# Loads issued within the norms, and a new order of reads and MLP steps in the tick of the local layer

## What was changed

The last norm of a sublayer is now emitted by the next sublayer, which hands it the DMAs to issue (fetch), memsets to do on GpSimd (fill) and the semaphores to clear. The input is loaded in pieces inside the first norm, its copy for the residual is read again from the input, and the output is stored from the last norm. In the long local layer, the mask is staged in another tile, VectorE multiplies a projected group by the tables before ScalarE squares it, the bank is free after the square, VectorE sums the squares of a group one group later, the steps of the MLP stand at the end of their half tick, and the high part of a filled input is taken one quarter later. The diff, cut to its core (the signatures and the same move of loads in the other sublayers are left out):

```diff
-def layernorm(chip, tag, src, dst, gain=None, shift=None, spans=None):
+def fetches(copies, sem):
+
+    return [(t[:], d, sem) for t, d in copies]
+
+
+def layernorm(chip, tag, src, dst, gain=None, shift=None, spans=None, fetch=(), clears=(), ready=None, arrive=None, store=None, fill=None):
...
+        @block.sync
+        def _(sp):
+            for t, d, sem in fetch:
+                sp.dma_start(t, d).then_inc(sem, 16)
+            for sem in clears:
+                sp.sem_clear(sem)
+            if store is not None:
+                for c in range(N):
+                    sp.wait_ge(normed, c + 1)
+                    sp.dma_start(*store(c)).then_inc(stored, 16)
+                sp.wait_ge(stored, 16 * N)
+
+        if fill is not None:
+            @block.gpsimd
+            def _(pool):
+                fill(nc.gpsimd)
+
         @block.tensor
         def _(pe):
+            if ready is not None:
+                pe.wait_ge(*ready)
+
             def average(c):
...
+                if arrive is not None:
+                    pe.wait_ge(arrive[c], 16)
...
-        x0 = nc.dram_tensor(f"{tag}_x0", (P, TOK), F32, kind="Internal").ap()
-        g_in, saved, back_in, joined = [chip.sem(f"{tag}_{n}") for n in ("g_in", "saved", "back_in", "joined")]
-        with nc.Block() as block:
-            @block.sync
-            def _(sp):
-                for t, d in copies:
-                    sp.dma_start(t[:], d).then_inc(g_in, 16)
-                sp.dma_start(x0[:, :], chip.x[:, :]).then_inc(saved, 16)
-                sp.wait_ge(g_in, 16)
-                sp.wait_ge(saved, 16)
-        layernorm(chip, f"{tag}_ln1", chip.x, h, gain=gains[:, 0:1])
-        mamba(chip, f"{tag}", h, 2, 8, True)
+        w, early = load(chip, ctx, [f"{tag}_in_w", f"{tag}_conv_w"])
+        early.append((chip.ident, chip.dram["ident"]))
+        early_in, fixed_in, back_in, joined = [chip.sem(f"{tag}_{n}") for n in ("early_in", "fixed_in", "back_in", "joined")]
+        x_in = [chip.sem(f"{tag}_x_in{c}") for c in range(NCH)]
+        fixed = copies + [(chip.mean_mat, chip.dram["mean_mat"]), (chip.eps, chip.dram["eps"])]
+        x_pieces = [(chip.x[:, tok(c)], chip.dram["xT"][:, tok(c)], x_in[c]) for c in range(NCH)]
+        layernorm(chip, f"{tag}_ln1", chip.x, h, gain=gains[:, 0:1], ready=(fixed_in, 16 * len(fixed)), arrive=x_in,
+                  fetch=fetches(fixed, fixed_in) + x_pieces + fetches(early, early_in))
+        mamba(chip, f"{tag}", h, 2, 8, True, w[f"{tag}_in_w"], w[f"{tag}_conv_w"], early_in, len(early))
         layernorm(chip, f"{tag}_ln2", chip.x, h, gain=gains[:, 1:2])
...
-                sp.dma_start(back[:, :], x0[:, :]).then_inc(back_in, 16)
+                sp.dma_start(back[:, :], chip.dram["xT"][:, :]).then_inc(back_in, 16)
...
-    mamba(chip, tag, chip.x, 1, 64, False)
+    with ExitStack() as ctx:
+        w, early = load(chip, ctx, [f"{tag}_in_w", f"{tag}_conv_w"])
+        early_in = chip.sem(f"{tag}_early_in")
+        chip.norm_before(fetches(early, early_in))
+        mamba(chip, tag, chip.x, 1, 64, False, w[f"{tag}_in_w"], w[f"{tag}_conv_w"], early_in, len(early))
...
+        w, routing = load(chip, ctx, [f"{tag}_{n}" for n in ("router_w", "router_b", "order")])
+        e_w, of_experts = load(chip, ctx, [f"{tag}_{n}" for n in ("gsel", "w1", "w3", "w2")])
+        r_in, e_in = chip.sem(f"{tag}_r_in"), chip.sem(f"{tag}_e_in")
+        chip.norm_before(fetches(routing, r_in) + fetches(of_experts, e_in))
+        router(chip, tag, chip.x, gT, w[f"{tag}_router_w"][:, :], w[f"{tag}_router_b"][:, :], w[f"{tag}_order"], r_in, len(routing), False, None)
+        experts(chip, tag, chip.x, gT, 5, 4, 1, ACT.Silu, e_w, e_in, len(of_experts))
...
+            chip.norm_before(fetches(copies, w_in) + fetches([(index, chip.dram[f"{tag}_index"])], index_in) + fetches(tables, tables_in))
...
+        loads = [(t["tabs"], dram["tabs"])] + [(t[n], dram[n][0]) for n in attn_names] + [(t[n], dram[n]) for n in fixed_names]
+
+        def zeros(pool):
+            pool.memset(t["hb"][:, :, :], 0.0).then_inc(cleared, 1)
+            pool.memset(t["kx"][:, :, :, :], 0.0).then_inc(cleared, 1)
+            for part in ("h_high", "h_low"):
+                pool.memset(t[part][:, :, :].bitcast(F32), 0.0).then_inc(cleared, 1)
+
+        chip.norm_before(fetches(loads, first_in), zeros)
         with nc.Block() as block:
-            @block.sync
-            def _(sp):
-                loads = [(t[n], dram[n][0]) for n in attn_names]
-                loads += [(t[n], dram[n]) for n in fixed_names] + [(t["tabs"], dram["tabs"])]
-                for a, d in loads:
-                    sp.dma_start(a[:], d).then_inc(first_in, 16)
-                sp.wait_ge(first_in, 16 * len(loads))
...
+        mask_in = wo[:, 1, :, :].rearrange("p h d -> p (h d)")[:, 0:(3 + depth) * KEYS].rearrange("p (m k) -> p m k", k=KEYS)
+        wqkv_in, tabs_in, wo_in, w1_in, w2_in, fixed_in = [chip.sem(f"{tag}_{n}") for n in "wqkv_in tabs_in wo_in w1_in w2_in fixed_in".split()]
+
+        def layer_loads(l):
+            return [(tabs[:, l % 2, :, :, :, :], dram["tabs"][l], tabs_in), (qk_s[:, l % 2, :], dram["qk_s"][l], tabs_in),
+                    (wqkv[:, :], dram["wqkv"][l], wqkv_in), (wo[:, l % 2, :, :], dram["wo"][l], wo_in)]
+
+        chip.norm_before([(mask_in, dram["mask"], fixed_in), (seen[:, :], dram["seen"], fixed_in),
+                          (vec[:, :, :], dram["vec"].rearrange("l p v -> p l v"), fixed_in)] + layer_loads(0)
+                         + [(w1[:, :, :], dram["w1"][0], w1_in), (w2[:, :, :], dram["w2"][0], w2_in)])
+        w_high, w_low = tile("w_high", [P, 3 * INNER], F32R), tile("w_low", [P, 3 * INNER], F32R)
...
                 if kind == "g":
-                    pe.wait_ge(t2_in, i + 1)
+                    pe.wait_ge(sq_in, i + 1)
...
@@ -3342,18 +3330,19 @@
                     if 1 <= k <= PARTS:
                         for u in values_at(n + 1):
                             values(u, k - 1)
-                        mlp(n, k - 1)
                     if k == 1 and 1 <= n <= NU:
                         mix(n - 1)
                     if k == 1 and 2 <= n < NU + 2:
                         project_out(n - 2)
                     if k == 2 and 1 <= n <= NU:
                         turn_outputs(n - 1)
+                    if 1 <= k <= PARTS:
+                        mlp(n, k - 1)
 
         @block.scalar
         def _(act):
             def square(g):
-                act.wait_ge(proj_ps, g + 1)
+                act.wait_ge(t2_in, g + 1)
                 need(act, ssq_in, g - 1)
                 bank = A[place_A["g", g] % 2]
                 nc.scalar.activation(sq[:, g % 2, :, :, :], bank[:, :].rearrange("p (h a c) -> p h a c", h=GH, a=2),
@@ -3412,6 +3401,8 @@
                 need(act, h_low_in, s)
                 need(act, out_in, s - BATCH + 1)
                 nc.scalar.activation(hb[0:D // 2, used(s)], chip.xw[0:D // 2, steps[s][1], used(s)], ACT.Copy).then_inc(hb_in, 1)
+
+            def high_part(s):
                 act.wait_ge(hb_in, s + 1)
                 act.wait_ge(late_in, s + 1)
                 if s >= 2:
@@ -3458,17 +3449,18 @@
 
             nc.scalar.preload_act_table_set(LN_EXP)
             fill(0)
+            high_part(0)
             act.wait_ge(fixed_in, 16 * 3)
             for c in range(CHUNKS):
                 split(0, c)
             for n in range(-AHEAD, END):
                 for k in range(QUARTERS):
                     for g in groups_at(n + AHEAD, k):
-                        square(g)
                         if g % 2 == 0 and g >= 2:
                             inverse_norms(g // 2 - 1)
                         if g >= LAG:
                             keep_group(g - LAG)
+                        square(g)
                     if k == QUARTERS - 1 and n + AHEAD == NU - 1:
                         inverse_norms(NG // 2 - 1)
                         for g in range(NG - LAG, NG):
@@ -3481,10 +3473,11 @@
                                 keep_weights(n - 1, i)
                         if 0 <= n < NU:
                             exponents(n)
+                    if k == 2 and n in fill_at:
+                        high_part(fill_at[n])
                     if 1 <= k <= PARTS:
                         for u in values_at(n + 1):
                             keep_values(u, k - 1)
-                        mlp(n, k - 1)
                     if k == 1 and 1 <= n <= NU:
                         outputs(n - 1)
                     if k == 1 and n in fill_at:
@@ -3544,7 +3539,7 @@
                     if k == 1 and 0 <= n < NU:
                         share(n)
                     if 1 <= k <= PARTS:
-                        mlp(n, k - 1)
+                        mlp(n - (k == 1), 2 - k)
 
         @block.vector
         def _(dve):
@@ -3554,11 +3549,14 @@
                 x = A[place_A["g", g] % 2][:, :].rearrange("p (h a c) -> p h a c", h=GH, a=2)
```

(89 more changed lines are left out.)

158 lines of the change are left out of this document (51 added, 107 removed).

## The program it belongs to

```python
def _layernorm(x): m, v = mean(x), var(x); return (x - m) / sqrt(v + 1e-5)
x = L0_attn_x                                   # eight sublayers, each followed by a norm
x = _layernorm(x + mamba_and_mlp(x, ...))       # L0_attn
x = _layernorm(x + mixture_of_experts(x, ...))  # L0_ffn
x = _layernorm(x + mamba(x, ...))               # L1_attn
x = _layernorm(x + attention_and_experts(x, ...))  # L1_ffn
x = _layernorm(x + hyena_convolution(x, ...))   # L2_attn
x = _layernorm(x + local_transformer(x, ...))   # L2_ffn, DEPTH = 6
x = _layernorm(x + attention(x, ...))           # L3_attn
x = _layernorm(x + local_transformer(x, ...))   # L3_ffn, DEPTH = 2
```

```python
qkv = shift_tokens(x) @ Wqkv                    # 16 heads of 64
q, k = l2norm(q) * qs, l2norm(k) * ksc
q = q * cos * scale + rotate_half(q) * sin * scale
k = k * cos * inv + rotate_half(k) * sin * inv
sim = einsum(q, k of this and the previous window of 32) * 8, masked
x = softmax(sim) @ v @ Wo + x
xn = layernorm(shift_tokens(x)) * g + bln
a, gate = split(xn @ W1 + b1)
x = a * gelu(gate) @ W2 + b2 + x
```

## The kernel as it stood

| | us |
|---|---|
| median of 3 runs | 4444.85 |
| lowest and highest | 4412.74, 4530.97 |
| the profiled execution's own time | 4405.38 |
| its span on the slowest core (eight cores 4381.4 to 4403.5) | 4403.5 |
| PE busy | 3454.2 (78%) |
| DVE busy | 2980.6 (68%) |
| POOL busy | 2306.2 (52%) |
| ACT busy | 2285.1 (52%) |

### Its profile

The page is one execution under the profiler, slowest core; times in us unless marked ns, Lnnn a source line. Parts: engine busy times, 40 slices in busy tenths (PEclk is TensorE's granted clock), DMA queues, the critical chain, the costliest instruction groups (busy, mean ns, idle before and its releaser), DMA issues. The chain is left out here.

```text
span 4403.5 us, 82388 instructions; the slowest of 8 cores (4381.4 to 4403.5 us)
## 1 busy us (share of the span) xinstructions
PE 3454.2 (78%) x29860; PEld 2047.5 (46%) x29860; DVE 2980.6 (68%) x4393; ACT 2285.1 (52%) x4524; POOL 2306.2 (52%) x2105
## 2 busy tenths in 40 slices
PE   5677778695878749956688888888888888796977
PEld 2122223331222436614266666666666666554655
DVE  5899982447999764455477776767776776486543
ACT  3744443225554426621166666666776766542654
POOL 0699980002998007703176666655666666255632
PEclk8699897696677859967689999899999999885977
DMA  1122110001222000032132232222322222100000
GB/s 45 40 72 72 70 55 24 11 0 39 99 97 77 3 21 1 1 106 67 41 101 86 69 109 69 75 98 71 110 85 92 77 70 78 41 1 26 1 22 3
DMA packets 108132, 244.98 MB, mean 56 GB/s; under 512 B 19639, under 2 KB 37759, under 8 KB 105810
## 3 DMA queue, kind: packets, MB, share of 16 engines
q1 hardware_dynamic: 106770, 236.56, 16.5%
q0 software_dynamic: 960, 3.15, 0.2%
HBM read 188.25 MB, written 51.39 MB: 54 GB/s over the span
## 5 line engine op out<-in xcount | busy, mean ns | idle before, releaser
L3504 POOL TENSOR_TENSOR L_ffn_t<-L_ffn_t 128x512 f32<-128x512 f32 x328 | 422.6, 1289 | 543.2 <-DVE L_ffn_t L3561 542.9
L497 PE MATMUL L_attn_Y<-L_attn_hC,ident 128*128 128x512 f32 x768 | 503.1, 759 | 42.3 <-POOL L_attn_hC L575 36.1
L3559 DVE TENSOR_TENSOR L_ffn_t<-L_ffn_A,L_ffn_tabs_in 128x512 f32<-128x512 f32 x328 | 224.9, 686 | 250.1 <-issue 182.3
L517 ACT ACTIVATE L_attn_dA<-L_attn_dt,L_attn_A 128x512 f32<-128x512 f32 x384 | 257.1, 688 | 225.8 <-DVE L_attn_h L656 221.9
L3515 POOL TENSOR_TENSOR L_ffn_t<-L_ffn_t,L_ffn_rn 128x512 f32<-128x512 f32 x328 | 350.0, 1067 | 24.6 <-POOL L_ffn_rn L3510 0.4
L568 POOL TENSOR_TENSOR L_attn_dBx<-L_attn_dtx,L_attn_Bs 128x512 f32<-128x512 f32 x256 | 318.5, 1273 | 6.2 <-DVE L_attn_h L656 6.0
L3213 PE MATMUL L_ffn_T<-ident,L_ffn_t 128*128 128x128 f32 x1312 | 222.2, 296 | 117.6 <-ACT L_ffn_oT L3408 71.5
L3359 ACT ACTIVATE L_ffn_sq<-L_ffn_A 128x512 f32<-128x512 f32 x328 | 195.5, 596 | 213.1 <-PE L_ffn_A L3195 211.1
L3195 PE MATMUL L_ffn_A<-L_ffn_w_high,L_ffn_h_high 128*128 128x512 f32 x496 | 250.7, 505 | 44.9 <-DVE L_ffn_w_low L3602 27.9
L486 PE MATMUL L_attn_Cb<-L_attn_parts,L_attn_pick 64*128 64x512 f32 x256 | 152.0, 594 | 167.6 <-DVE L_attn_hC L666 130.9
L3213 PEld LDWEIGHTS L_ffn_T<-ident,L_ffn_t 128*128 128x128 f32 x1312 | 168.2, 151 | 201.3 <-issue 92.4
(11 more groups left out here) (470 smaller groups left out, 9281.9 us busy)
## 6 DMA issues: line engine op xcount, KB each, us to landing
L_ffn_vs<-L_ffn_vd SPq DMA_DIRECT2D x552, 128.0 KB
L_attn_Bs<-L_attn_Brows SPq DMA_DIRECT2D x128, 512.0 KB, 3.6
L_ffn_vd<-L_ffn_vn SPq DMA_DIRECT2D x64, 512.0 KB, 2.6
L_ffn_wqkv_in<-in_L_ffn_wqkv SPq DMA_DIRECT2D x6, 1536.0 KB, 6.9
L_ffn_tabs_in<-in_L_ffn_tabs SPq DMA_DIRECT2D x8, 512.0 KB, 7.0
L_ffn_wo_in<-in_L_ffn_wo SPq DMA_DIRECT2D x6, 512.0 KB, 8.3
L_ffn_vd<-L_ffn_vn SPq DMA_DIRECT2D x8, 384.0 KB, 3.0
L_ffn_w_in<-in_L_ffn_w SPq DMA_DIRECT2D x6, 384.0 KB, 3.3
```

Of the source, the lines that this page charges most:

```text
L497: nc.tensor.matmul(Y[o][:, half(s)], chip.ident[:, :], hC[:, k % HC, :], start=state(s) == 0, stop=state(s) == NS - 1).then_inc(Y_ps, 1)
L517: nc.scalar.activation(dA[k % DA][:, :], dt[:, o, span(s)], ACT.Exp, scale=A[:, o, state(s):state(s) + 1]).then_inc(dA_in, 1)
L3504: nc.gpsimd.tensor_tensor(now, now, t2[:, g % 2, :, :, :], ALU.add).then_inc(sum_in, 1)
L3559: nc.vector.tensor_tensor(t1[:, g % GRING, :, :, :], x, table(0), ALU.mult).then_inc(t1_in, 1)
```

## A guess before measuring

PE was taken to bound the local layer without being full, with no overlap at the seams. 80 us at the seams plus 60 us in that layer, off about 4425 us, gave 4285 us (4205 to 4370).

## Measured

The edit cost 4.0% of the run time.

The changed kernel took 4563.62 us (median of four executions; 4557.66 to 4691.6), the kernel before 4428.8 us beside it (median of four; 4368.4 to 4530.97). In some executions a die ran at a lower granted clock and took some per cent longer: the medians here include them, the ratios and what is called an undisturbed execution leave them out, and of the profile of the last experiment only cores 0 to 3 are read. The ratio is 1.0403, with a 95% interval of 1.0361 to 1.0445: the kernel became about 4% slower. The profiled execution had its slowest core at 4555.9 us.

The account below looks back on a forecast made before the run.

Parts of the forecast that it names:

- the way to the other side: Long local layer: ScalarE stands at the square, copies and banks come late, PE stands 60 us per 1000 more; 4430 us.
- The seams, 80 us: Between sublayers: loads issued under a norm or a block earlier remove waits for weights, 77 us named, 80 us taken.
- The three load waits of PE and VectorE: At the seams: first product of the step size 30.1 us, filter product 17.5, mask of the long local layer 16.4.
- the SyncE wait at the start: At the kernel's start: SyncE held blocks for 6.8 us, on the path.
- the one ahead of the last layer: Ahead of the last layer: SyncE held blocks for 6.2 us, on the path.
- A bank is freed after as much work in series as before, so most of VectorE's waits turn into ScalarE's: Long local layer: two VectorE reads, then the square, free a bank; so only a quarter of 155 us per 1000 is gained.
- A quarter of PE's idle time, 60 us, gained by order: Long local layer: of PE's 155 idle us per 1000, order gains 40 per 1000, 60 us in all.

Follow-up runs that it names:

- the last experiment: Changed kernel with the second quarter's square moved behind ScalarE's copies and exponentials, and the MLP's steps put back ahead of the mixing: 4361.61 us, median of four.

## Review

### Why the prediction was wrong

Forecast were 4285 us (4205 to 4370) from some 4425 us before, by 80 us at the seams between sublayers and 60 us in the long local layer. Measured were 4563.6 us against 4428.8 us as medians of all executions, and 4.0% slower (3.6 to 4.5%) by the ratio of the undisturbed ones. The step that failed is the one on the long local layer: that VectorE's waits turn into ScalarE's at no cost while a new order gains 60 us. The forecast did name the way to the other side that came: ScalarE stands at the square until VectorE's products are done, and its copies behind it come late. But it priced this at 60 us per 1000 us of PE's time, some 100 us for the layer, and gave a slower kernel a chance of 0.05; it was 270 us. Its price was also added up short: 96 us lost and 80 us gained on 4425 us are 4441 us, where it named 4430 us. And the start was some 30 us high: twelve undisturbed executions of the kernel before have a median of 4394 us.

**The main cause of the outcome.** ScalarE squares a projected group only after VectorE's two products now. In the second quarter of a tick VectorE reaches those products behind four operations on the scores and a sum of squares; ScalarE, which goes through its instructions in order, stands at the square (282 us in all), and behind it stand the copies of the turned softmax weights (turned so that they can be a matmul's operand) and the exponentials. PE waits 203 us for the former ahead of the mixing, VectorE 194 us for the latter. The layer went from 1617 to 1889 us. Moving this one square behind those copies, with everything else of the change left, brought the layer to 1648 us and the kernel to 4346.0 us, 0.987 of before; putting the whole order of readers back brought 1612 us and 4325.2 us, 0.982 of before. The Trainium skill, PSUM — Partial Sum Buffer, section Engine vs sequencer instructions, calls the queues of ScalarE, VectorE and GpSimd "strict FIFO"; the timelines agree: with the turned weights ready at 2918.7 us, their copy began at 2920.2 us, behind the square.

**The seams, 80 us: right in kind, mis-sized.** The three load waits of PE and VectorE (64 us together) and the SyncE wait at the start are gone from the trace, the one ahead of the last layer too; a new wait of 8.3 us on a weight of the first layer's MLP and one of 6.9 us on the first piece of the input came in. The changed kernel reached the long local layer 93 us earlier and needed 24 us less behind it, 117 us; with the loads alone and the layer's old order it was 100 us in the profiled execution, and 57 us (11 to 104) by the ratio of whole executions, whose two undisturbed ones lay 80 and 100 us under before.

**A bank is freed after as much work in series as before, so most of VectorE's waits turn into ScalarE's: the waits did move, and that the move costs nothing is the step that failed.** VectorE's idle time ahead of its first read of a group fell from 164.8 to 28.8 us per 1000, and ScalarE stands for VectorE at the square. The bank (the PSUM bank that PE projects a group into) was not the main trouble: with the one square moved behind the copies and the bank still held until then, 240 of 277 us came back. But a wait does not keep its price when it changes engines. Before, VectorE had 29% of its time free in the 1000 us read, and of PE's 213 idle us in the layer's window 42 ended on anything of VectorE's. The trace of before also says less than the forecast took from it: of the 164.8 us it lays 41.3 us to the square, and 123.5 us to nothing that the profile shows. Behind ScalarE's wait stand copies that PE and VectorE wait for at once. The prediction priced the idle time, not what stands behind it.

**A quarter of PE's idle time, 60 us, gained by order: nothing was.** With the MLP's steps at the end of their half tick the wait of the group transposes for the copy of the turned outputs did fall (1.7 us in place of 48.6 us per 1000), but with the old order of readers and the new places the layer took 1612 us, with both old 1608 us: the wait went elsewhere, among others to one of 32.3 us for the copy of the turned groups ahead of the scores, which did not stand among the longest before. The MLP's products had also been PE's work while the softmax weights were copied (put back there, with the new order of readers left, PE's wait for those copies fell from 203 to 119 us). Taken from there, they cost 4 us with the old order of readers, 39 us with the new one without the blocking, and 151 us with the blocking, when the copies came late. The prediction took the two changes of order as separate terms; alone they cost 130 and 4 us, together 281 us.

**What it left out: the clock.** Outside 100 us at each end of the layer, PE stood idle for 364 us in place of 213 us, and its mean granted clock went from 0.95 to 0.86: the lower of its two levels, 1.2 GHz, held for 457 us in place of 147 us, the upper one, 2.4 GHz, for the rest. The same matmuls took 1325 us in place of 1206 us. So 118 of the 270 us are slower matmuls, and they follow the stalls: with the square moved the clock was 0.95 again and PE's busy time 1202 us. This agrees with the Trainium skill, TensorE: Matmul & The Clock Gate, section What's actually happening, by which the default state of the clock is throttled and activity releases it.

What stays open is the last 39 us of the layer (1648 against 1609 us), which the MLP's new places cost even with the square moved. PE then waits 38 us for that square ahead of the output product, a wait that goes when the MLP's products stand there again; but other waits of PE change both ways with it, and the MLP's places on the four engines were not tried one by one.

### What to carry to other kernels

When two engines read the same buffer, ask for each order what stands behind the second reader in its queue, and whether PE or the softmax chain needs it; do not put a wait on a busier engine ahead of copies that free or feed PE. If the order must change, put the second reader behind those copies in the stretch of the tick where the first is late. Work that seems misplaced may be what fills a latency, so changes of order are timed one at a time and together, and loads under a norm are timed apart from both.

### What the runs showed of the hardware

Nearly half of a loss that began with stalls was the clock: 151 us more idle time of PE brought 118 us of slower matmuls, as PE's idle share went from 15% (213 of 1419 us) to 22% (364 of 1689 us) and the mean granted clock from 0.95 to 0.86 (457 us at 1.2 GHz in place of 147 us). The kernel with only the MLP's steps put back lay between: 297 of 1541 us idle, a clock of 0.92, 1244 us busy. With the one square moved behind the copies it was 251 of 1453 us idle and 0.95 again.
